# Scan state of even and odd heads on two halves of the partitions

## The diff under test

The state of the even heads lies on partitions 0 to 63 and that of the odd heads on partitions 64 to 127, each 256 columns wide. C is written to both halves. C times state becomes two matmuls, each with 64 rows of the array and 256 columns, into the right halves of two banks, the second of them the state sum's. The state sum becomes two matmuls, each on 64 columns of the array. Because of the shared bank the state sum waits for VectorE's read of the C product. The state's decay and its add run on 128 partitions and 256 columns; the decay of whole chunks is made with two small matmuls instead of one, one for each half.

```diff
--- before.py
+++ after.py
@@ -49,6 +49,7 @@
 DT_STEPS = LOG1P_TERMS + 6
 DT_ROUNDS = DT_STEPS - 1
 SEG_ROWS = 32
+CUM_COLS = 2 * CH * NH + CH * NH // 2
 CUM_ROWS = 3 * CH * NH
 LINE_STEPS = 3
 BROWS = 33
@@ -202,6 +203,8 @@
 LAST_STEP = NC + 3
 PLACES = range(1, 4)
 B_CB, B_XTR, B_SEG, B_YD, B_YO, B_ST, B_RING = 0, 1, 2, 3, 4, 5, 6
+HP = NH // 2
+PARITY = [slice(e * NS, (e + 1) * NS) for e in range(2)]
 
 
 def wait(eng, sem, n):
@@ -343,7 +346,7 @@
         cum_high, cum_part = sb("cum_high", [P, P], F32R), sb("cum_part", [P, P])
         cum_rows, seg_line = cum_part, cum_high
         seg_left = sb("seg_left", [P, 2, P], F32R)
-        decay = sb("decay", [P, 2, 3, CH * NH])
+        decay = sb("decay", [P, 2, CUM_COLS])
 
         seg_right = sb("seg_right", [P, NH * P], F32R)
         scan = sb("scan", [P, 2 * NH * P + 4 * DI])
@@ -354,7 +357,7 @@
         cb, btok = sb("cb", [P, P]), sb("btok", [P, NS])
         ss, yvar, yr = sb("ss", [P, NC]), sb("yvar", [P, NC]), sb("yr", [P, NC])
         yT, xo_raw = sb("yT", [P, 2, KI, P]), sb("xo_raw", [P, KD, OWN])
-        state, state_d = sb("state", [P, DI]), sb("state_d", [NS, DI])
+        state, state_d = sb("state", [P, DI // 2]), sb("state_d", [P, DI // 2])
 
         rope_parts = s.rope_parts
         bias_raw = rope_parts[0:1].rearrange("p a n -> p (a n)")[:, 0:D]
@@ -411,6 +414,21 @@
 
         def heads_at(c):
             return slice(c % CH * NH, (c % CH + 1) * NH)
+
+        def decay_in(c):
+            return decay[:, c // CH % 2, 0:CH * NH][:, heads_at(c)]
+
+        def decay_out(c):
+            return decay[:, c // CH % 2, CH * NH:2 * CH * NH][:, heads_at(c)]
+
+        def decay_all(c):
+            return decay[:, c // CH % 2, 2 * CH * NH:][:, c % CH * HP:(c % CH + 1) * HP]
+
+        def pairs(t):
+            return t.rearrange("p (h e d) -> p e h d", e=2, d=HD)
+
+        def off_rows():
+            return psum[:, B_YO:B_YO + 2, BANK // 2:BANK].rearrange("p e (h d) -> p e h d", d=HD)
 
         block = ctx.enter_context(nc.Block())
 
@@ -500,11 +518,11 @@
                 pool.wait_ge(xdt_ready, n + 1)
                 pool.wait_ge(ring_act, taken_by_act("cum", b, 0))
                 wait(pool, state_mm, n)
-                nc.gpsimd.tensor_tensor(heads_of(xw), heads_of(xdt), decay[:, b % 2, 1, heads_at(n)].unsqueeze(2).broadcast_to([P, NH, HD]),
+                nc.gpsimd.tensor_tensor(heads_of(xw), heads_of(xdt), decay_out(n).unsqueeze(2).broadcast_to([P, NH, HD]),
                                         ALU.mult).then_inc(xw_ready, 1)
                 wait(pool, state_ready, n)
-                nc.gpsimd.tensor_tensor(heads_of(state_d[:]), heads_of(state[0:NS, :]),
-                                        decay[0:NS, b % 2, 2, heads_at(n)].unsqueeze(2).broadcast_to([NS, NH, HD]), ALU.mult).then_inc(state_dec, 1)
+                nc.gpsimd.tensor_tensor(state_d[:].rearrange("p (h d) -> p h d", d=HD), state[:].rearrange("p (h d) -> p h d", d=HD),
+                                        decay_all(n).unsqueeze(2).broadcast_to([P, HP, HD]), ALU.mult).then_inc(state_dec, 1)
 
             def gate(c):
                 b, j = c // CH, c % CH
@@ -632,7 +650,7 @@
                     act.wait_ge(small_in, 16)
                     nc.scalar.activation(cum_high[:], src[:, CUM_ROWS:CUM_ROWS + P], ACT.Copy)
                     nc.scalar.activation(cum_part[:], src[:, CUM_ROWS:CUM_ROWS + P], ACT.Copy, scale=seg_rest)
-                    nc.scalar.activation(decay[:, b % 2].rearrange("p a b -> p (a b)"), src[:, 0:3 * CH * NH], ACT.Exp).then_inc(ring_act, 1)
+                    nc.scalar.activation(decay[:, b % 2, :], src[:, 0:CUM_COLS], ACT.Exp).then_inc(ring_act, 1)
                 elif kind == "qp":
                     nc.scalar.activation(s.pjq[:, n, :], src[:, 0:OWNP], ACT.Copy).then_inc(ring_act, 1)
                 elif kind == "ka":
@@ -658,7 +676,9 @@
                 if n == KI:
                     wait(act, yoff_mm, CH * (b - 1))
                     nc.scalar.activation(bT[0:NS, b % 2, :], conv[0:NS, KI, :], ACT.Silu, bias=conv_b[0:NS, KI:XT]).then_inc(xc_ready, 1)
-                    nc.scalar.activation(cT[0:NS, b % 2, :], conv[NS:P, KI, :], ACT.Silu, bias=conv_b[NS:P, KI:XT]).then_inc(xc_ready, 1)
+                    for rows in PARITY:
+                        i = nc.scalar.activation(cT[rows, b % 2, :], conv[NS:P, KI, :], ACT.Silu, bias=conv_b[NS:P, KI:XT])
+                    i.then_inc(xc_ready, 1)
                 else:
                     wait(act, xtr_mm, CH * (b - 1))
                     if b == 1:
@@ -933,7 +953,7 @@
                 dve.wait_ge(ring_act, taken_by_act("cum", c // CH, 0))
                 wait(dve, ss_ready, c - 1)
                 y = yv[:, c % 2, :]
-                nc.vector.tensor_tensor(heads_of(y), heads_of(psum[:, B_YO, :]), decay[:, c // CH % 2, 0, heads_at(c)].unsqueeze(2).broadcast_to([P, NH, HD]),
+                nc.vector.tensor_tensor(pairs(y), off_rows(), decay_in(c).rearrange("p (h e) -> p e h", e=2).unsqueeze(3).broadcast_to([P, 2, HP, HD]),
                                         ALU.mult).then_inc(yoff_in, 1)
                 dve.wait_ge(ydiag_mm, c + 1)
                 dve.wait_ge(xd_ready, c + 1)
@@ -942,7 +962,7 @@
             def next_state(c):
                 dve.wait_ge(state_mm, c + 1)
                 dve.wait_ge(state_dec, c + 1)
-                nc.vector.tensor_tensor(state[0:NS, :], psum[0:NS, B_ST, :], state_d[:], ALU.add).then_inc(state_ready, 1)
+                nc.vector.tensor_tensor(state[:], psum[:, B_ST, 0:DI // 2], state_d[:], ALU.add).then_inc(state_ready, 1)
 
             def row_done(c):
 
@@ -1179,8 +1199,11 @@
 
                     pe.wait_ge(dA_ready, b + 1)
                     n = CH * NH
-                    for q, m in enumerate((upto[:], after[:], ones[:])):
-                        i = nc.tensor.matmul(bank[:, q * n:(q + 1) * n].rearrange("p (c h) -> p c h", h=NH), m, dA[:, :, 0, :], start=True, stop=True)
+                    for q, m in enumerate((upto[:], after[:])):
+                        nc.tensor.matmul(bank[:, q * n:(q + 1) * n].rearrange("p (c h) -> p c h", h=NH), m, dA[:, :, 0, :], start=True, stop=True)
+                    for e, rows in enumerate(PARITY):
+                        nc.tensor.matmul(bank[rows, 2 * n:CUM_COLS].rearrange("p (c h) -> p c h", h=HP), ones[:, 0:NS],
+                                         dA[:, :, 0, :].rearrange("p c (h e) -> p c h e", e=2)[:, :, :, e], start=True, stop=True)
                     i = nc.tensor.matmul(bank[:, CUM_ROWS:CUM_ROWS + P], dA[:].rearrange("p c r h -> p (c r h)"), upto[:], start=True, stop=True)
                 elif kind == "tr2":
                     pe.wait_ge(xn2_ready, b + 1)
@@ -1253,7 +1276,9 @@
                     pe.wait_ge(mix_lo_ready, 1)
                 wait(pe, state_ready, c)
                 wait(pe, yT_ready, c - 1)
-                nc.tensor.matmul(psum[:, B_YO, :], cT[:, b % 2, tok], state[:], start=True, stop=True).then_inc(yoff_mm, 1)
+                for e, rows in enumerate(PARITY):
+                    i = nc.tensor.matmul(psum[:, B_YO + e, BANK // 2:BANK], cT[rows, b % 2, tok], state[rows, :], start=True, stop=True)
+                i.then_inc(yoff_mm, 1)
                 pe.wait_ge(m_ready, c + 1)
                 pe.wait_ge(xdt_ready, c + 1)
                 wait(pe, own_in, c)
@@ -1261,9 +1286,12 @@
                     here = slice(h * HD, (h + 1) * HD)
                     i = nc.tensor.matmul(psum[:, B_YD, here], lmat[:, c % 2, h * P:(h + 1) * P], xdt[:, here], start=True, stop=True)
                 i.then_inc(ydiag_mm, 1)
+                pe.wait_ge(yoff_in, c + 1)
                 pe.wait_ge(xw_ready, c + 1)
                 pe.wait_ge(cb_ready, c + 1)
-                nc.tensor.matmul(psum[0:NS, B_ST, :], btok[:], xw, start=True, stop=True).then_inc(state_mm, 1)
+                for e, rows in enumerate(PARITY):
+                    i = nc.tensor.matmul(psum[rows, B_ST, 0:DI // 2].rearrange("p (h d) -> p h d", d=HD), btok[:], pairs(xw)[:, e], start=True, stop=True)
+                i.then_inc(state_mm, 1)
 
             def y_transposed(c):
                 pe.wait_ge(y_ready, c + 1)
```

## What the kernel has to compute

```python
y = _chunked_ssd(x, dt, A, Bm, Cm) + x * D        # x: [b, l, 8 heads, 64], Bm, Cm: [b, l, 64]
# within _chunked_ssd, per chunk:
Y_diag = einsum('bcln,bcsn,bhcls,bcshp->bclhp', Cc, Bc, Lmat, xdt)
states = einsum('bcsn,bhcs,bcshp->bchpn', Bc, decay_states, xdt)
prev_states = (decayed sum of the states of the chunks before)
Y_off  = einsum('bcln,bchpn,bhcl->bclhp', Cc, prev_states, exp(Acum))
y = Y_diag + Y_off
...
x = x + mamba(layernorm(x)) + mix(layernorm(x))
x = x + attention(layernorm(x)) + experts(layernorm(x))
```

## Baseline

| what | value |
|---|---|
| median time, three runs | 479.64 us (479.62 to 488.38) |
| profiled execution: its time, span of its slowest core | 481.53 us, 479.8 us |
| spans of the 8 cores | 471.4 to 479.8 us |
| TensorE matmul busy, whole span | 439.1 us, 92% |
| VectorE, ScalarE, GpSimd busy | 325.6, 248.4, 217.2 us |
| 60 to 320 us (chunk scan and what follows): TensorE, VectorE busy | 234.93, 186.94 us of 260 |
| C times state (L1256), 60 to 320 us: passes, mean | 30, 656 ns |
| state sum (L1266), 60 to 320 us: passes, mean | 30, 649 ns |
| state add on VectorE (L945), 64x512, mean | 676 ns |

### Its profile

The page is one execution under the profiler, slowest core; times in us unless marked ns, Lnnn a source line. Parts: engine busy times, 40 slices in busy tenths (PEclk is TensorE's granted clock), DMA queues, the critical chain, the costliest instruction groups (busy, mean ns, idle before and its releaser), DMA issues. The chain is left out here.

```text
span 479.8 us, 8852 instructions; the slowest of 8 cores (471.4 to 479.8 us)
## 1 busy us (share of the span) xinstructions
PE 439.1 (92%) x3088; PEld 315.0 (66%) x3088; DVE 325.6 (68%) x673; ACT 248.4 (52%) x602; POOL 217.2 (45%) x253
## 2 busy tenths in 40 slices
PE   5899798699999899996898879999999999999996
PEld 2766566466777566774666658766677767676774
DVE  2696877987778876888586633358666666667433
ACT  2247564259356583671864423226455565555553
POOL 5230525565346645484386845125224444444420
PEclk9699999989999999997999959999999999999998
DMA  7910000000000000000000000031212222222100
GB/s 214 299 42 14 1 1 1 2 0 1 0 2 1 1 0 2 0 2 0 2 1 1 0 2 0 1 122 37 65 35 64 68 68 68 68 67 69 32 2 23
DMA packets 7789, 16.53 MB, mean 34 GB/s; under 512 B 1217, under 2 KB 4162, under 8 KB 7618
## 3 DMA queue, kind: packets, MB, share of 16 engines
q1 hardware_dynamic: 7600, 15.93, 11.0%
q10 hardware_dynamic: 146, 0.03, 0.1%
HBM read 15.70 MB, written 0.26 MB: 33 GB/s over the span
## 5 line engine op out<-in xcount | busy, mean ns | idle before, releaser
L1790 ACT ACTIVATE probs<-psum 128x512 f32<-128x512 f32 (+1 forms) x80 | 44.3, 553 | 47.6 <-PE psum L1653 27.4
L1900 DVE TENSOR_REDUCE part_max<-psum 128x1 f32<-128x512 f32 (+1 forms) x80 | 49.2, 633 | 28.6 <-PE psum L1628 21.4
L513 POOL TENSOR_TENSOR yv<-yv,scan 128x512 f32<-128x512 f32 x16 | 21.4, 1336 | 96.0 <-DVE scan L940 96.0
L1563 POOL TENSOR_TENSOR ex_lo<-ex_raw,ex_hi 128x768 fp32r<-128x768 f32 x22 | 41.1, 1868 | 46.9 <-ACT ex_hi L1762 46.9
L840 DVE SCALAR_TENSOR_TENSOR conv<-pre,small,conv 128x512 f32<-128x512 f32 x60 | 48.9, 871 | 0.3
L102 PE MATMUL psum<-stage 128*128 128x512 f32 (+1 forms) x80 | 36.6, 458 | 4.9 <-DVE stage L816 3.7
L690 ACT ACTIVATE yT<-psum 128x512 f32<-128x512 f32 x16 | 9.5, 595 | 56.1 <-PE psum L1272 56.1
L1262 PEld LDWEIGHTS psum<-scan 128*128 128x128 f32 x256 | 32.8, 201 | 8.2 <-issue 8.2
L1667 PE MATMUL psum<-probs,values 128*32 128x128 f32 (+3 forms) x768 | 35.0, 256 | 0.0
L503 POOL TENSOR_TENSOR scan<-scan,decay 128x512 f32<-128x512 f32 x16 | 24.4, 1524 | 22.5 <-DVE scan L921 22.4
L1580 POOL TENSOR_TENSOR h_lo<-gated,h_hi 128x256 fp32r<-128x256 f32 x22 | 16.2, 735 | 38.2 <-ACT h_hi L1838 38.2
(11 more groups left out here) (284 smaller groups left out, 1243.3 us busy)
## 6 DMA issues: line engine op xcount, KB each, us to landing
ex_raw<-in_experts SPq DMA_DIRECT2D x22, 384.0 KB, 3.3
scan<-in_factors SPq DMA_DIRECT2D x1, 2048.0 KB, 16.3
x<-in_u SPq DMA_DIRECT2D x3, 512.0 KB, 18.7
xc<-in_w_xbc SPq DMA_DIRECT2D x1, 640.0 KB, 9.2
zs<-in_w_zdt SPq DMA_DIRECT2D x1, 520.0 KB, 6.8
x<-in_u SPq DMA_DIRECT2D x2, 256.0 KB, 3.5
wo<-in_w_out SPq DMA_DIRECT2D x1, 512.0 KB, 19.7
k_parts<-in_w_own SPq DMA_DIRECT2D x1, 274.0 KB, 5.7
```

The source lines that it names most:

```text
L1563: nc.gpsimd.tensor_tensor(w_lo[:, e % WRING, :], w_raw[:, e % RAWS, :], w_hi[:, e % WRING, :].bitcast(F32), ALU.subtract).then_inc(w_lo_re ...
L1790: nc.scalar.activation(probs[:, n % PRING, 0:w], psum[:, B_S + n % 2, 0:w], ACT.Exp, scale=float(DH) ** -0.5).then_inc(prob_ready, 1)
L1900: nc.vector.tensor_reduce(part_max[:, p % 2, sp % SPH, first // BANK:first // BANK + 1], psum[:, MAX_BANKS[u], 0:w], AX, ALU.max).then_inc ...
```

## Expected

TensorE's own time was taken to bound the chunk scan, except where it waits for VectorE. A 6.3 us gain, 3.5 us lost, and small terms about cancelling were netted to 3 to 4 us: 476 us, range 470 to 482.

## Timing with the edit

New time over old: 1.0204, so slower.

The changed kernel took 489.69 us against 479.72 us, a ratio of 1.0204 (95% interval 1.0175 to 1.0232): 10.0 us slower, outside the predicted 470 to 482 us and on the other side. The interval, which includes 2%, leaves out slow executions, in which several cores ran at a much lower clock, and the medians do not; without them these are 488.58 and 479.64 us, so the loss is 9 to 10 us.

What follows compares the result with a forecast made beforehand.

Steps and rivals of the forecast that it cites:

- The halves side by side: Chunk scan: both array halves work at once, saving 0.35 us per product, 0.7 us a chunk, 11 us at most.
- The gain in the chunks that did not wait: In the 9 chunks where TensorE does not wait for VectorE, shorter products gain 0.7 us each, 6.3 us.
- The new wait: In 7 chunks already waiting before the transposes, the state sum comes behind VectorE's read: 0.5 us lost each, 3.5 us.
- ScalarE's second copy of C: On ScalarE, with the extra small matmuls, costs about what VectorE's halved state add gives back, perhaps a microsecond.
- The prediction's strongest way to a slower kernel: Halves run in turn, state sum behind the read in most chunks: 8 to 10 us added; over 2% slower: 0.06.

## Afterwards

### Why the prediction was wrong

**The halves side by side: right.** The prediction took 0.35 us off each of the two products of a chunk. C times state (the C product) went from 0.94 to 0.64 us and the state sum from 1.0 to about 0.6 us where the clock was full, some 0.7 us a chunk together; the product within the chunk, between them, takes 0.1 us longer (1.93 instead of 1.82 us). The Trainium skill, page "TensorEngine Tiling (Array Packing)", section "Key Properties", says that different tiles of the array can run matmuls in parallel; the trace agrees, with 0.64 against 0.94 us, short of a half.

**The gain in the chunks that did not wait: the first step that failed.** The prediction let TensorE's own time set the end of every chunk except where it already waits, so nine chunks were to gain 0.7 us each, 6.3 us. (Its own terms, 6.3 less 3.5, make 2.8 us, not the 3 to 4 it goes on with.) They gained next to nothing, even at full clock. On core 4, eight chunks ran at full clock throughout in both kernels, and in them TensorE had waited at most 0.44 us for VectorE's read of the C product; each from its C product to the next, they add up to 112.9 us before and 113.7 us after. In one of them 13.60 us became 14.20, with a new wait of 1.07 us for that read. What TensorE saves ahead of the read, it stands waiting for it. With the state sum in another bank, so without a wait for the read ahead of it, the same eight chunks add up to 111.7 us, 1.2 less than before, where 0.7 us a chunk would be 5.6: the transposes behind still wait for that read, and the front of a block for ScalarE.

**The new wait: seen, but priced wrongly, the second step that failed.** The prediction charged 0.5 us in each of 7 chunks, 3.5 us, for the state sum that now stands behind VectorE's read of C times state. That prices TensorE's time as if its clock stayed as it was. In the changed kernel TensorE reaches the read sooner and has one matmul group less to fill the time with; in one chunk on core 4 it waited 2.00 us instead of 1.40, and the matmuls behind it ran 0.43 us apart instead of 0.23. The wait added to the kernel before, with nothing else changed, cost 6.4 us, but with a state sum of full length behind it.

**The main cause of the 9 to 10 us is the fall of TensorE's clock behind its waits: the wait for VectorE's read that the shared bank imposes ahead of the state sum, and one for ScalarE.** The scan here is the stretch from the first C product to the last; the ranges are over the 8 cores of the profiled execution:

| kernel | median time, us | scan, us | of it at the lower clock, us |
|---|---|---|---|
| before | 479.72 | 225.3 to 226.4 | 12 to 15 |
| changed | 489.69 | 232.4 to 235.5 | 29 to 42 |
| changed, dummy matmuls (nobody reads them) in the wait | 481.69 | 225.4 to 226.5 | 9 to 17 |
| changed, state sum in another bank, no wait for the read ahead of it | 481.81 | 225.2 to 230.7 | 21 to 41 |
| that, with dummy matmuls ahead of its waits | 473.78 | 218.9 to 221.9 | 0 to 10 |

In the mean of the cores the changed kernel's scan is 7.6 us longer. The five chunks with long waits for the read (1, 2, 6, 8 and 10, counted from 0) make 4.1 us of it, with 24 us instead of 11 at the lower clock. Chunk 11 makes 3.3 us, with 5.5 us instead of none; there TensorE stood 2.99 us on core 4 for ScalarE at the front of a block, 1.71 before. The other nine chunks make 0.2.

The third row shows that this is clock: the wait for the read is left in, the five chunks have no low clock, and 7 to 8 us come back. That is more than the change had added in them, as the dummy matmuls also prevent falls that the kernel before had. Chunk 11 stays long there; in the last row, with dummy matmuls ahead of the front of the blocks too, it is 0.7 us over the kernel before, against 4.2 in the fourth. The fourth row shows that the wait for the read costs about as much, but not how: its clock stays low and its time falls all the same.

ScalarE's second copy of C alone cost the kernel before 2.6 us; the prediction had set that, with the extra small matmuls, against a gain on VectorE of about 1 us. The 2.0 to 2.2 us left in the third and fourth rows are about that size; that they are this copy isn't shown.

**The clock's account.** The granted clock has two levels here, 1.2 and 2.4 GHz, so a core with mean c and span s spent 2 x (1 - c) x s at the lower one. Before, core 1 (479.8 us, 0.960) spent 38.4 us so and core 4 (472.0 us, 0.978) 20.8 us, with the same instructions: 7.8 us of span for 17.6 us at the lower level, 0.44 us each. On core 4 of the changed kernel (484.0 us, 0.951) it is 47.4 us, 26.6 more; at 0.44 that makes 11.7 of the 12.0 us by which this core became longer. Of these 12.0 us, 6.8 lie in the scan (226.0 to 232.8 us, with 15.7 us more at the lower level, which makes 6.9); the rest lies ahead of it and behind it, where the cores of the kernel before differ by as much among themselves. It is an estimate from one pair of cores, which differ almost only outside the scan, and low clock in a stretch where TensorE would wait anyway costs less: the fourth row of the table has nearly as much low clock as the second, in a shorter scan.

**Where the expected gain went.** Into waits, as the eight chunks at full clock show, and into the clock. With the state sum in another bank and TensorE kept busy ahead of its long waits, the kernel took 473.78 us, against 481.81 us without the dummy matmuls; its cores' clock was 0.976 to 0.990 against 0.946 to 0.962. That is 5.9 us less than the kernel before, but the same dummy matmuls weren't tried there, so how much of it the halves give isn't shown: its scan has 0 to 10 us at the lower clock, against 12 to 15 there.

The Trainium skill, page "TensorE: Matmul & The Clock Gate", section "HAM oscillation — how this bites in real kernels", tells of a kernel whose TensorE drops to half clock in each wait between its matmul groups and starts the next group slow. The trace agrees in kind, with the 0.43 against 0.23 us behind a wait of 2.00 us in one chunk.

**The prediction's strongest way to a slower kernel** was put at about 488 us: halves one after the other and the state sum at full price behind the wait. The time came close, but not for that reason; the halves did overlap.

**What stays open.** With both halves in one bank, one after the other, and no wait before the state sum, the kernel also took 490.03 us, at clocks of 0.935 to 0.958, and in one chunk the clock was low with no wait in the rows ahead. So the clock can fall in this stage without the wait too. Whether half-array matmuls one at a time or the pause between them did it there wasn't separated. Half-array matmuls side by side do not by themselves bring it down: with the state sum in another bank and the waits filled, two cores ran the whole scan at full clock.

### What to carry to other kernels

Where TensorE is nearly always busy, price a new wait by what follows it too: in one chunk here a wait that grew from 1.40 to 2.00 us came with half clock in the next microseconds. Before two matmul groups are given one bank, look at who reads it and when: the reader's place in its own program order becomes TensorE's wait. And a saving on TensorE ahead of a wait for another engine was worth nothing here by itself (112.9 us became 113.7 in the eight chunks at full clock); it lengthens the gap, so look at the granted clock behind it. The Trainium skill, page "PSUM — Partial Sum Buffer", section "PSUM bank collisions raise a hardware error", says that two engines must not use the same partitions of a bank at once, even in different columns. That is why one run moved the state sum to another bank rather than simply leaving the wait out; no run here shows such a collision.

### What the runs showed that was not expected

Dummy matmuls whose result nobody reads made the changed kernel 7 to 8 us faster, in waits that lasted as long as before (in chunk 10 the state sum started 7.34 us behind the C product, 7.33 us without them). Cores of one execution that run the same instructions differed by 8.4 us of span (471.4 to 479.8 us in the kernel before), in step with their granted clock. Two half-row products one after the other, with a semaphore between them, took 1.38 us, against 0.94 us for the full-height product and 0.64 us for the two halves side by side.
